# A new order of the calls of all five engines in an attention and transformer kernel

## The diff under test

The lists of all five engines get a new order: the same calls in another sequence, with none added or taken away. TensorE's list also holds the waits that let it overwrite a bank once it has been read; these follow the new order and have values to match. The functions that are called do not change. The order was found by a search that counted VectorE and GpSimd as shutting one another out, and in which the first loads stand in an older order: x, the identity, x, the value weights and the projection weights ahead of the layer's weights. The five lists are reordered throughout; shown here is the beginning of each.

```diff
--- before.py
+++ after.py
@@ -1255,82 +1255,82 @@
 def order_on_sync(sp, a, t):
     T = Tile
+    a.load_x(0)
+    a.load_ident()
+    a.load_x(1)
+    a.load_wv()
+    a.load_wqk()
     t.load_weights("q", 0, 0)
-    a.load_x(0)
-    a.load_x(1)
-    a.load_wqk()
-    a.load_ident()
-    a.load_bvo()
-    a.load_x(3)
-    a.load_wo()
     t.load_weights("k", 0, 0)
     a.load_cmask()
-    a.load_wv()
+    a.load_tables()
+    a.load_bvo()
+    a.load_wo()
+    t.load_weights("v", 0, 0)
+    a.load_x(3)
     a.load_x(2)
-    t.load_weights("v", 0, 0)
-    a.load_tables()
+    t.load_weights("wo", 0, 0)
     a.load_shared()
-    t.load_weights("wo", 0, 0)
+    t.copy_v(T(0))
+    t.load_weights("w1", 0, 0)
+    t.copy_v(T(1))
     t.load_weights("w1", 0, 1)
-    t.copy_v(T(0))
-    t.copy_v(T(1))
+    t.first_row(T(0))
+    t.first_row(T(1))
     t.copy_v(T(2))
-    t.load_weights("w1", 0, 0)
     t.shift_rows(T(0))
     t.copy_v(T(3))
-    t.first_row(T(0))
-    t.refill_tables(0)
-    t.first_row(T(1))
     t.shift_rows(T(1))
-    t.copy_v(T(4))
+    t.first_row(T(2))
     t.load_weights("w2", 0, 0)
     t.shift_rows(T(2))
-    t.first_row(T(2))
...
 def order_on_gpsimd(pool, a, t):
     T = Tile
+    a.rope_table(0)
+    t.zero_start()
+    a.rope_table(1)
     a.x_plus_bo(0)
     a.x_plus_bo(1)
-    a.rope_table(0)
     a.x_plus_bo(2)
-    a.inverse_std(0)
-    a.inverse_std(1)
+    a.rope_table(2)
     a.x_plus_bo(3)
-    t.zero_start()
-    a.x_plus_bo(4)
-    a.rope_table(1)
-    a.rope_table(2)
     a.rope_table(3)
     a.rope_table(4)
     a.rope_table(5)
     t.zero_corners()
+    a.inverse_std(0)
+    a.x_plus_bo(4)
+    a.inverse_std(1)
     a.x_plus_bo(5)
-    a.rope_table(6)
+    a.x_plus_bo(6)
+    a.x_plus_bo(7)
     a.inverse_std(2)
     t.k_sum(T(0))
-    t.q_sum(T(0))
     t.inverse_norms(T(0), 1)
     t.k_scaled(T(0))
-    t.q_sum(T(1))
...
 def order_on_scalar(act, a, t):
     T, Q = Tile, Pair
-    t.weights_high("q", 0, 0)
     a.x_out(0)
     a.x_out(1)
+    t.weights_high("q", 0, 0)
     a.k_high(0, 0)
+    a.k_high(0, 1)
     a.q_high(0)
-    a.k_high(0, 1)
     a.exponential(0)
     a.exponential(1)
+    t.weights_high("k", 0, 0)
     a.probs_out(0, 0)
     a.exponential(2)
     a.probs_out(1, 0)
     a.exponential(3)
     a.probs_out(2, 0)
-    t.weights_high("k", 0, 0)
     t.weights_high("v", 0, 0)
     a.probs_out(3, 0)
     a.x_out(2)
@@ -1590,177 +1590,176 @@
     t.weights_high("wo", 0, 0)
     t.x_high(T(0))
     a.k_high(1, 0)
...
 def order_on_vector(dve, a, t):
     T, Q = Tile, Pair
     a.scale_wq()
-    t.weights_low("q", 0, 0)
-    a.q_low(0)
     a.k_low(0, 0)
     a.k_low(0, 1)
+    a.q_low(0)
     a.least(0)
-    a.v_out(0)
     a.least(1)
+    t.weights_low("q", 0, 0)
     a.inverse_sum(0)
     a.least(2)
+    a.v_out(0)
     a.inverse_sum(1)
     a.least(3)
     a.inverse_sum(2)
     a.z_out(0)
+    t.weights_low("k", 0, 0)
+    a.inverse_sum(3)
     a.z_out(1)
-    a.inverse_sum(3)
     a.y_sum(0)
+    a.z_out(2)
     a.statistics(0)
-    a.z_out(2)
     a.variance(0)
     a.y_sum(1)
     a.statistics(1)
+    a.y_sum(2)
+    a.variance(1)
     a.normed(0)
-    a.variance(1)
-    a.y_sum(2)
+    t.weights_low("v", 0, 0)
     a.statistics(2)
-    t.weights_low("k", 0, 0)
+    t.x_low(T(0))
     a.normed(1)
-    a.z_out(3)
-    t.x_low(T(0))
-    t.weights_low("v", 0, 0)
+    a.q_low(1)
...
@@ -2670,19 +2670,19 @@
     a.scores(1)
     pe.wait_ge(a_read.s_low, 1)
     a.scores(2)
+    pe.wait_ge(a_read.s_low, 2)
+    a.scores(3)
     pe.wait_ge(a_read.ql_done, 1)
     pe.wait_ge(a_read.kl_done, 2)
     a.turn_probs(0, 0)
-    pe.wait_ge(a_read.s_low, 2)
-    a.scores(3)
     a.turn_probs(1, 0)
     pe.wait_ge(a_read.v_done, 1)
     a.values(0)
     pe.wait_ge(a_read.pT_done, 1)
     a.turn_probs(2, 0)
+    a.output(0)
     pe.wait_ge(a_read.zT_done, 1)
     a.values(1)
-    a.output(0)
     pe.wait_ge(a_read.pT_done, 2)
     a.turn_probs(3, 0)
     pe.wait_ge(a_read.zT_done, 2)
@@ -2694,103 +2694,101 @@
     a.turn_x(3)
     pe.wait_ge(a_read.y_done, 2)
     a.output(2)
+    pe.wait_ge(a_read.pT_done, 4)
+    a.project_qk(1)
+    pe.wait_ge(a_read.y_done, 3)
+    t.turn_x(T(0))
     pe.wait_ge(a_read.zT_done, 3)
     a.values(3)
-    pe.wait_ge(a_read.y_done, 3)
-    t.turn_x(T(0))
-    pe.wait_ge(a_read.pT_done, 4)
-    a.project_qk(1)
     pe.wait_ge(a_read.s_low, 4)
     t.project_k(T(0))
     pe.wait_ge(t_read.dve_xT, 1)
...
```

More of the change, by code:

```diff
@@ L1936, in order_on_scalar @@
-    t.exponential(T(14), 2)
+    t.v_out(T(14))
+    t.exponential(T(14), 0)
+    t.exponential(T(14), 1)
+    t.probs_out(T(13), 0)
+    t.o_high(T(12))
+    t.exponential(T(14), 2)
+    t.gated_high(Q(4), 2)
     t.v_out(T(15))
     t.exponential(T(14), 3)
+    t.probs_out(T(13), 1)
     t.gelu(Q(4), 3)
     t.mixed_out(T(13))
+    t.gelu(Q(4), 4)
+    t.q_high(T(15))
+    t.gelu(Q(4), 5)
     t.gated_high(Q(4), 3)
-    t.gelu(Q(4), 4)
     t.h_high(Q(5))
+    t.exponential(T(14), 4)
+    t.k_high(T(15))
@@ L2049, in order_on_vector @@
     t.k_sin(T(0), 1)
+    a.k_low(1, 1)
+    a.z_out(3)
+    t.norms(T(0), 1)
+    t.clip(T(0), 1)
+    t.x_low(T(1))
+    t.norms(T(0), 0)
     a.least(4)
+    a.normed(2)
+    t.clip(T(0), 0)
     t.q_sin(T(0), 0)
-    t.x_low(T(1))
     t.q_sin(T(0), 1)
     t.q_cos(T(0))
-    t.norms(T(0), 1)
     a.y_sum(3)
-    t.clip(T(0), 1)
-    t.norms(T(0), 0)
+    t.k_cos(T(1))
+    t.norms(T(1), 1)
+    t.k_sin(T(1), 0)
+    a.inverse_sum(4)
+    t.k_sin(T(1), 1)
     a.statistics(3)
     a.variance(3)
-    a.inverse_sum(4)
-    a.normed(2)
+    t.clip(T(1), 1)
+    t.norms(T(1), 0)
+    a.v_out(1)
+    t.k_low(T(0))
+    t.q_low(T(0))
     t.q_sin(T(1), 0)
@@ L2207, in order_on_vector @@
     t.least_of(T(4), 3)
+    a.variance(7)
+    t.x_low(T(6))
     a.normed(7)
+    t.q_sin(T(5), 1)
+    t.o_low(T(2))
+    t.least_of(T(4), 4)
+    t.q_cos(T(5))
+    t.inverse_sums(T(4), 0)
+    t.least_of(T(4), 5)
+    t.norms(T(5), 0)
+    t.middle(T(2))
+    t.clip(T(5), 0)
+    t.least_of(T(4), 6)
+    t.k_cos(T(6))
+    t.k_sin(T(6), 0)
+    t.least_of(T(4), 7)
     t.q_sin(T(6), 0)
-    t.middle(T(2))
+    t.k_sin(T(6), 1)
     t.normed(T(0))
-    t.least_of(T(4), 4)
-    t.least_of(T(4), 5)
@@ L2234, in order_on_vector @@
[L2234 to L2243 removed]
+    t.least_of(T(5), 1)
+    t.norms(T(6), 1)
+    t.least_of(T(5), 2)
+    t.clip(T(6), 1)
+    t.least_of(T(5), 3)
+    t.norms(T(6), 0)
+    t.h_affine(Q(0))
+    t.least_of(T(5), 4)
+    t.o_low(T(3))
+    t.least_of(T(5), 5)
+    t.statistics(T(2))
+    t.least_of(T(5), 6)
@@ L2291, in order_on_vector @@
     t.h_low(Q(1))
+    t.gated_low(Q(0), 4)
+    t.clip(T(7), 0)
     t.gated(Q(0), 5)
-    t.gated_low(Q(0), 4)
     t.middle(T(5))
     t.gated_low(Q(0), 5)
-    t.w2_tail(0)
-    t.inverse_sums(T(7), 0)
+    t.least_of(T(7), 0)
+    t.least_of(T(7), 1)
+    t.least_of(T(7), 2)
+    t.least_of(T(7), 3)
+    t.statistics(T(4))
     t.statistics(T(5))
-    t.least_of(T(7), 4)
+    t.gated(Q(1), 0)
     t.x_new(T(0))
-    t.gated(Q(1), 0)
-    t.least_of(T(7), 5)
-    t.x_low(T(8))
     t.normed(T(4))
@@ L2553, in order_on_vector @@
+    t.o_low(T(12))
     t.least_of(T(14), 5)
-    t.gated(Q(4), 3)
-    t.norms(T(15), 0)
-    t.o_low(T(12))
+    t.q_low(T(15))
     t.least_of(T(14), 6)
+    t.h_low(Q(5))
+    t.inverse_sums(T(14), 0)
     t.gated(Q(4), 4)
-    t.h_low(Q(5))
-    t.clip(T(15), 0)
-    t.gated_low(Q(4), 3)
-    t.least_of(T(14), 7)
-    t.gated(Q(4), 5)
-    t.inverse_sums(T(14), 0)
-    t.k_low(T(15))
-    t.q_low(T(15))
+    t.middle(T(12))
+    t.gated_low(Q(4), 3)
+    t.gated(Q(4), 5)
+    t.least_of(T(14), 7)
@@ L2567, in order_on_vector @@
+    t.k_low(T(15))
+    t.clip(T(15), 0)
     t.gated_low(Q(4), 4)
+    t.inverse_sums(T(14), 1)
     t.gated_low(Q(4), 5)
-    t.middle(T(12))
     t.least_of(T(15), 0)
-    t.gated(Q(5), 0)
-    t.inverse_sums(T(14), 1)
     t.least_of(T(15), 1)
     t.least_of(T(15), 2)
+    t.least_of(T(15), 3)
+    t.statistics(T(12))
+    t.o_low(T(13))
     t.x_new(T(8))
-    t.o_low(T(13))
-    t.statistics(T(12))
     t.final_statistics(T(8))
+    t.gated(Q(5), 0)
+    t.least_of(T(15), 4)
     t.normed(T(12))
-    t.gated(Q(5), 1)
@@ L2581, in order_on_vector @@
-    t.least_of(T(15), 3)
-    t.middle(T(13))
-    t.least_of(T(15), 4)
-    t.inverse_sums(T(15), 0)
-    t.least_of(T(15), 5)
+    t.middle(T(13))
+    t.least_of(T(15), 5)
+    t.least_of(T(15), 6)
+    t.least_of(T(15), 7)
+    t.inverse_sums(T(15), 0)
+    t.gated(Q(5), 1)
+    t.statistics(T(13))
+    t.final(T(8))
     t.x_new(T(9))
-    t.least_of(T(15), 6)
-    t.gated_low(Q(5), 0)
-    t.least_of(T(15), 7)
-    t.statistics(T(13))
     t.inverse_sums(T(15), 1)
     t.final_statistics(T(9))
+    t.normed(T(13))
@@ L2727, in order_on_tensor @@
     t.turn_k(T(0))
+    pe.wait_ge(t_read.dve_qr, 1)
+    t.project_q(T(1))
+    pe.wait_ge(a_read.y_done, 4)
+    a.project_v(1)
+    pe.wait_ge(a_read.pT_done, 5)
+    t.turn_q(T(0))
```

(131 more changed lines are left out.)

1413 lines of the change are left out of this document (656 added, 757 removed).

## What the kernel has to compute

```python
x = _layernorm(x + _L0_attn_ref(x, ...))          # q,k,v; causal softmax; @ wo + bo
x = _layernorm(x + _L0_ffn_ref(x, ...))           # two layers of the following

def _layer(x, wqkv, qs, ksc, wo, lg, lb, w1, b1, w2, b2):
    h = shift_token(x)                            # second half of the width from the row before
    q, k, v = split(h @ wqkv)                     # 8 heads of 64
    q = l2norm(q) * qs;  k = l2norm(k) * ksc
    q, k = rotary_xpos(q, k)
    x = x + local_attention(q, k, v) @ wo         # window 128, looks one window back
    h = layernorm(shift_token(x)) * lg + lb
    a, g = split(h @ w1 + b1)
    return x + (a * gelu(g)) @ w2 + b2
```

## Baseline

| | |
|---|---|
| median of 3 runs | 378.96 us (378.84 to 387.89) |
| profiled execution | 381.05 us |
| its span, slowest core (the cores: 371.3 to 379.3) | 379.3 us |
| TensorE matmul busy | 340.5 us (90%) x2724 |
| VectorE busy | 294.0 us (78%) x824 |
| ScalarE busy | 284.0 us (75%) x666 |
| GpSimd busy | 269.4 us (71%) x282 |

### One profiled run, no edit

The page is one execution under the profiler, slowest core; times in us unless marked ns, Lnnn a source line. Parts: engine busy times, 40 slices in busy tenths (PEclk is TensorE's granted clock), DMA queues, the critical chain, the costliest instruction groups (busy, mean ns, idle before and its releaser), DMA issues.

```text
span 379.3 us, 8281 instructions; the slowest of 8 cores (371.3 to 379.3 us)
## 1 busy us (share of the span) xinstructions
PE 340.5 (90%) x2724; PEld 293.8 (77%) x2724; DVE 294.0 (78%) x824; ACT 284.0 (75%) x666; POOL 269.4 (71%) x282
## 2 busy tenths in 40 slices
PE   0689799999899999899899999999999989998974
PEld 0276587787777897798799889888888789998873
DVE  0145999999999998879868996986987896857553
ACT  2335458989668999899668999999999879853340
POOL 0113999998788999987953968799997976811332
PEclk9999999999999999999989999999999999999986
DMA  7980013032113125200011001024220201001001
GB/s 139 276 208 18 3 36 98 2 105 67 33 30 92 28 81 152 64 9 2 6 37 58 2 3 28 3 83 139 40 79 8 61 1 36 10 22 35 16 14 41
DMA packets 13246, 20.50 MB, mean 54 GB/s; under 512 B 2466, under 2 KB 7956, under 8 KB 13076
## 3 DMA queue, kind: packets, MB, share of 16 engines
q1 hardware_dynamic: 13204, 19.98, 19.5%
HBM read 13.68 MB, written 1.05 MB: 39 GB/s over the span
## 4 chain that ended last, share of the span: by engine, by line
PE 28%; DVE 10%; ACT 6%; issue 5%; POOL 1%; DVEq 1%; DMA 1%; SPq 0%; POOLq 0%; ACTq 0%
PE p_pair L156 5%; PE p_pair L158 4%; PE p_pair L157 4%; PE p_mixed L156 3%; PE p_mixed L157 3%; PE p_mixed L158 3%; PE p_values L1201 2%; DVE gT_l L1087 2%; ACT prob L862 1%; DVE prob L1015 1%; PE p_turn L1182 1%; PE p_turn L1189 1%; ACT pT_mixed L884 1%; DMA x_mid_and_shifted<-x_mid_and_shifted 1%; DVE h_norm L1057 1%
## 5 line engine op out<-in xcount | busy, mean ns | idle before, releaser
L862 ACT ACTIVATE prob<-prob,least 128x256 f32<-128x256 f32 (+1 forms) x128 | 62.3, 489 | 8.7 <-DVE least L1015 8.2
L1015 DVE CUSTOM_DVE_ANT_0 prob<-p_pair,mask,inv_norm 128x256 f32<-128x256 f32 (+1 forms) x128 | 55.5, 456 | 8.2 <-PE p_pair L158 5.1
L730 POOL TENSOR_TENSOR inv_norm<-norm_clipped,minus_half 128x8 f32<-128x8 f32 x32 | 53.4, 1671 | 8.7 <-DVE norm_clipped L991 8.0
L156 PE MATMUL p_pair<-hT_h,w_h 128*128 128x256 f32 (+1 forms) x176 | 51.7, 294 | 4.4 <-DVE hT_l L1071 4.2
L157 PE MATMUL p_pair<-hT_l,w_h 128*128 128x256 f32 (+1 forms) x176 | 49.6, 282 | 0.0
L158 PE MATMUL p_pair<-hT_h,w_l 128*128 128x256 f32 (+1 forms) x176 | 49.6, 282 | 0.0
L156 PE MATMUL p_pair<-wqkv_h,xT_h 128*128 128x512 f32 x96 | 40.9, 426 | 2.8 <-DVE xT_l L942 1.8
L156 PEld LDWEIGHTS p_pair<-hT_h,w_h 128*128 128x128 f32 (+1 forms) x176 | 33.2, 189 | 6.4 <-DVE gated L1080 2.9
L157 PE MATMUL p_pair<-wqkv_l,xT_h 128*128 128x512 f32 x96 | 37.9, 395 | 0.0
L158 PE MATMUL p_pair<-wqkv_h,xT_l 128*128 128x512 f32 x96 | 37.7, 393 | 0.0
L157 PEld LDWEIGHTS p_pair<-hT_l,w_h 128*128 128x128 f32 (+1 forms) x176 | 33.2, 189 | 0.2
(11 more groups left out here) (161 smaller groups left out, 1173.5 us busy)
## 6 DMA issues: line engine op xcount, KB each, us to landing
v_prev_first<-v_own_first SPq DMA_DIRECT2D x32, 128.0 KB, 2.4
wqkv_as_it_came<-in_w_all SPq DMA_DIRECT2D x6, 512.0 KB, 5.1
w_as_it_came<-in_w_all SPq DMA_DIRECT2D x4, 704.0 KB, 4.6
w_as_it_came<-in_w_all SPq DMA_DIRECT2D x2, 640.0 KB, 3.8
x_rows<-in_x SPq DMA_DIRECT2D x4, 256.0 KB, 8.5
rope_tab<-in_tab_base SPq DMA_DIRECT2D x1, 1024.0 KB, 9.6
wo_as_it_came<-in_w_all SPq DMA_DIRECT2D x2, 512.0 KB, 8.0
rope_tab<-in_tab_base SPq DMA_DIRECT2D x2, 512.0 KB, 3.5
```

The lines of the kernel that those rows point to most:

```text
L156: pe.matmul(out, lh, rh, start=start, stop=False)
L730: pool.tensor_tensor(r[:, t.slot(2), heads], rt[:, heads], half[:, heads], ALU.pow).then_inc(pool_r[n], 1)
L862: act.activation(prob[:, h, cols], prob[:, h, cols], ACT.Exp, bias=least[:, h:h + 1], scale=-1.0, accum_out=rsum[:, h:h + 1]).then_inc(act ...
L1015: dve.tensor_tensor_reduce(prob[:, h, cols], p_score[h % 2][:, c0 + cols.start:c0 + cols.stop], mask[:, a.slot(2), cols], r[:, a.slot(2), ...
```

## A guess before measuring

The prediction took TensorE to bound the kernel. Identity 2.0 us plus value weights 1.5 us gave 3.5 us at the start, middle and end zero: 379.0 - 3.5 gives 375.5 us, between 369.0 and 384.0 us.

## Timing with the edit

The edit saved 1.5% of the run time.

| | before | after |
|---|---|---|
| median | 378.9 us (378.73 to 387.89, 4 runs) | 372.8 us (371.67 to 373.22, 4 runs) |
| ratio | | 0.9845, 95% interval 0.9821 to 0.9870 |
| profiled execution | 381.05 us | 371.67 us |
| spans of the cores, mean (least to most) | 375.0 us (371.3 to 379.3) | 365.3 us (361.8 to 369.9) |

The change makes the kernel 6.1 us faster. Intervals read from the traces are therefore given as what they are, and the gain in time goes by the medians. One execution of the kernel before (387.89 us) ran in a slower state of the chip and is left out of the ratio, as is one of 407.89 us of the second experiment.

What follows compares the result with a forecast made beforehand.

Steps and rivals of the forecast that it cites:

- TensorE bounds the kernel: Whole kernel: TensorE busy 340.54 of 379.30 us; reordering can return only part of its 38.76 us idle time.
- The identity comes 2.0 us earlier: Start: identity issued near 1.2 us instead of 3.24, same 7.42 us to use, serving the first matmul: 2.0 us saved.
- The value weights save 1.5 us of a 2.8 us wait: Start: value weights' load moves from 9.22 to near 2.2 us, removing a 2.8 us wait; 1.5 us counted.
- The start saves 3.5 us: First loads: earlier identity (2.0 us) and value weights (1.5 us) together gain 3.5 us.
- The middle counts zero: Between 20 and 360 us: a reshuffle among engines, counted as zero, with several us of scatter either way.
- The strongest way to a slower time: 20 to 360 us: small slacks become waits, 16.95 us idle doubles, about 392 us; slower by over 2%: 0.07.
- The end, for which the forecast counted nothing: Last 19.3 us, 7.69 us idle: chain of narrow product, statistics and store, hardly touched by the diff; no gain.

Runs made afterwards that it cites:

- the second experiment: Kernel after the change with only SyncE's first loads, up to the first w1 weights, put back into the old order: 379.07 us, ratio 0.9981.

## Afterwards

### Why the forecast's number held though its parts did not

The forecast was 375.5 us, all of it gained at the start, in a range from 369.0 to 384.0 us; measured were 372.8 us, with a ratio of 0.9845 (0.9821 to 0.9870) to the kernel before. The main cause of the gain is one that the forecast did not have. In the old order GpSimd's splits of weights held up steps of VectorE that TensorE waited for; the new order has the splits where they hold up little. With these splits nearly left out, the old order took 374.02 us, a ratio of 0.9855 (0.9834 to 0.9876), 5.4 us less. The new order without them took 372.3 us, 0.9820 (0.9782 to 0.9859), which can't be told from its own 0.9845. The smaller cause is the start: without the splits the two orders are 1.7 us apart, and the old order gained 2.0 and 1.4 us when the new first loads were put in and one bias no longer held VectorE up. The mean of the eight cores' spans, over all executions, says the same: 375.3 us before and 368.9 us without the splits, 366.7 us after and 366.5 us without them. So 6.4 us go with the splits in the old order, 0.2 us in the new one, and 2.4 us with all the rest.

In the two profiled executions, averaged over the cores, 4.7 us are gained before the layers' first tile and 5.1 us between the first and the last tile. The 5.1 us repeat in every kernel with the one order or the other to about 1 us; the start does not repeat as well (3.5 us in the pair without the splits). The parts also don't add up in the time: the new order with the old first loads took 379.07 us, a ratio of 0.9981 (0.9951 to 1.0011), so that 5.2 us go with the loads there, although the stretch between the tiles kept 4.2 us of its gain: this kernel came to the layers' first tile 1.3 us later than the kernel before.

That the number held is in part luck. The forecast's 3.5 us were to come from the start, which gave 1.4 to 2.0 us in the time; the larger part came from the middle, which it had counted as zero, and its range, 15 us wide, would also have held no gain at all.

**TensorE bounds the kernel, and only its idle time can be won back: half right.** Matmuls are the same 2724, and TensorE's idle time on the slowest core fell from 38.8 us to 34.2 us (369.9 less 335.7). But its busy time fell as well, by 4.8 us, so that half of the 9.4 us between these two spans is not idle time. Some 3.6 us of it lie in the products with the last weights, w2 (a matmul with their low part took 304 ns on the mean before and 289 ns after), the last of which run in the stretch from 360 us on; the granted clock there was 0.79 of full speed before and 0.88 after, on the mean between its two levels of 1.2 and 2.4 GHz. This differs from core to core and from execution to execution, and on the mean of the cores TensorE's busy time fell by 3.0 us.

**The identity comes 2.0 us earlier, as it is issued 2.0 us earlier and takes the same 7.42 us to its use: right in direction, mis-sized.** The first matmul came 5.4 us earlier (9.4 to 4.0 us, mean of the cores), because the time from issue to use fell as well, to 3.0 us. The layer's q weights, 512 KB, used to be queued ahead of it. With these weights alone put back to the head of the loads, the identity was issued only 0.5 us later but used at 8.24 us instead of 4.26 us; the mean of the cores' spans rose by 1.5 us. A load's time to landing belongs to its place in the queue and is not carried along when the load is moved.

**The value weights save 1.5 us of a 2.8 us wait: not settled.** With their load alone moved back behind the mask, TensorE waited 2.2 us for them again, but the kernel took 373.19 us, ratio 0.9835 (0.9785 to 0.9886), against 0.9845 for the whole change, and the mean of the cores' spans was 0.5 us longer. The interval can't show 1.5 us, and the 1.8 us by which the layers' first tile came later is no more than two executions with the same beginning differ by (0.8 and 1.9 us in two pairs).

**The start saves 3.5 us, all of it put down to the loads: close in size (4.7 us to the layers' first tile in the two profiled executions, 3.3 to 3.5 us in other pairs, and 1.4 to 2.0 us in the time), but the loads alone gave nothing.** The new first loads in the old order gave 380.12 us, a ratio of 1.0008 (0.9977 to 1.0039): nothing, though the first score matmul came 5.0 us earlier. The forecast followed the loads that move forward and not the one that moves back: the bias of the values, from 3.71 to 8.12 us. In the old list of VectorE the step that needs it stands ahead of the second score step, and both waited 3.1 us for it. With the bias loaded early the kernel took 377.91 us, ratio 0.9942 (0.9910 to 0.9975); with only that one step placed two score steps later, 378.44 us, ratio 0.9960 (0.9939 to 0.9981). So the loads and the order of VectorE's list are worth little without each other.

**The middle counts zero, a reshuffle with scatter either way: wrong, and the largest miss.** From the layers' first tile to the last it gained 5.1 us in the traces (4.2 us with the old loads, and none in the three kernels with the old order and new loads: 240.0, 240.6 and 240.1 us against 240.0). The cause was in the trace of before, and the description of the change names the pair of engines. Where GpSimd splits weights for 2.4 to 3.2 us, steps of VectorE that read only SBUF stand still until the split ends (a reduce, 0.65 to 0.69 us in all 32 cases, a statistics step, 0.41 to 0.43 us in all 16, and a reciprocal, 0.17 us, are the exceptions seen): 2.06 instead of 0.38 us, 2.52 instead of 0.42, 1.63 and 2.20 instead of 0.68. TensorE waited 1.08, 1.81, 1.05 and 1.33 us behind these four, the last of them after the last tile's start. Steps of VectorE with an operand in PSUM ran beside the same splits at their usual length (0.41 us). The new order has the splits at other places: the longest step of the low part of the gated values fell from 2.52 to 1.50 us, that of the low part of the normed rows from 2.20 to 1.00 us, and VectorE was busy for 288.2 us instead of 294.0 with the same instructions. Leaving the splits out of the old order brought 5.6 us of that stretch (240.0 to 234.3) and 5.4 us of time, out of the new order 0.6 us of the stretch (234.9 to 234.2). The waits of VectorE for GpSimd's results stayed the same without the splits (2.4, 1.9 and 0.3 us), which speaks for the holding up, and against GpSimd's results being late, as what cost the time. Splits are not the only such instructions: without them some steps of VectorE still took 1.0 to 1.5 us. The Trainium skill's page "SBUF — State Buffer", section "Who interferes with whom", states that a VectorE instruction with two SBUF inputs, or in a mode that uses two ports, and a GpSimd instruction that reads SBUF can't run at once, and that the one issued second waits for the whole of the other. The trace agrees: the split was issued first in each of the four, and the step ended 0.15 to 0.55 us after it.

**The strongest way to a slower time, small slacks in the middle turning into waits up to 392 us: did not happen.** From the first to the last tile the kernel took 234.9 us instead of 240.0, and from there to the last new x 94.4 us after 94.2 (mean of the cores); the one wait of TensorE that is new and over 2 us there (2.5 us, for ScalarE) did not turn the sum. The end, for which the forecast counted nothing, gave nothing.

### What to carry to other kernels

Look through VectorE's groups for a maximum far above the median (2524 ns against 419 ns here) and see what GpSimd does at that moment: a long GpSimd instruction off the critical path can stop a short VectorE step on it, and moving the long one was worth nearly as much here as removing it (5.1 and 5.6 us of the same stretch). When loads are reordered, follow those that move back as well as those that move forward, and for each find the step that waits for it and what stands behind that step in its engine's list. The time from issue to landing went with the bytes queued ahead here (3.0 us behind 256 KB, 6.5 us behind 768 KB), so work it out anew for the new place.

### What the runs showed of the hardware

- A GpSimd instruction of 2.4 to 3.2 us with operands in SBUF held up VectorE's elementwise steps that read only SBUF by up to 2.1 us each (2.52 instead of 0.42 us), and left those that read PSUM, and reduces, statistics steps and reciprocals, at their usual length (0.41, 0.67, 0.41 and 0.17 us). The ten splits together lengthened VectorE's busy time by 9.8 us in one order (294.0 against 284.1) and by 0.8 us in the other (288.15 against 287.34).
- A 64 KB load was used 3.0 us after its issue with one 256 KB load ahead of it, and 6.5 us after with 512 KB more ahead; the bias, a small vector broadcast to all partitions (160 KB written), landed 10.4 us after its issue at 3.71 us and 12.7 us after its issue at 8.12 us, behind 1.2 MB and 3.5 MB of loads issued earlier (of which part had landed).
- At the start the cores differ by up to 6 us at tile 0 in one execution (34.1 to 40.4 us for the first layer matmul before, 30.2 to 35.8 us after). From there to the last new x the cores differ by 3.1 and 5.2 us. On the mean of the cores, two kernels with the same beginning still reached tile 0 at 36.2 and 36.9 us, and two others at 31.5 and 33.4 us. A difference of 1 or 2 us at the start is therefore not shown by one trace of each kernel, not even on this mean.
